# Four-layer residual block on eight cores: the rounded part of the output projection's weights written by converting DMAs

## The diff under test

The casts to `w_out.hi` on VectorE and ScalarE are gone. Instead, DMAs issued by GpSimd read the same weights from HBM a second time and write them converted to fp32r into `w_out_hi`, now a ring of three half steps (two chunks, 512 KB, each). The plain load into `w_out_st` stays, since the remainder needs the unrounded numbers; its ring has 4 slots instead of 5. In layer 1 VectorE and GpSimd make two remainders each per step (before: one and three); in layer 3 their division stays. The staging tile of layer 3's output adapter moves into a part of `kv_st`, with its gather later, and its split is made in two halves.

```diff
@@ -65,7 +65,10 @@
 
 
 W0_AT, WQKV1_AT, W2_AT, WQKV3_AT, WO3_AT = 0, 1, 1 + G, 2 + G, 2 + 2 * G
-IN_SLOTS, OUT_SLOTS = 8, 5
+IN_SLOTS, OUT_SLOTS = 8, 4
+
+
+ROUNDED = 3
 
 
 HI_HI, HI_LO, LO_HI = range(3)
@@ -175,7 +178,8 @@
         w_in_st = sb("w_in_st", [P, IN_SLOTS, PW])
         w_out_st = sb("w_out_st", [P, OUT_SLOTS, DM])
         w_in = pair("w_in", [P, 2, CH, PW])
-        w_out = pair("w_out", [P, CH, OW])
+        w_out_hi = sb("w_out_hi", [P, ROUNDED, 2, OW], F32R)
+        w_out_lo = sb("w_out_lo", [P, CH, OW], F32R)
         kv_st = sb("kv_st", [P, 2, CC, GPG * KVW])
         v = pair("v", [P, 2, NCH, HD])
         kT = pair("kT", [P, KEYS])
@@ -228,7 +232,8 @@
 
         b3_st, b3_hi, b3_lo = (kv_st[:].rearrange("p t c w -> p (t c w)")[:, i * PW:(i + 1) * PW] for i in range(3))
         b3_all = Pair(b3_hi.bitcast(F32R), b3_lo.bitcast(F32R))
-        ao_st = sb("ao_st", [P, G, HG * RANK3])
+        ao_st = kv_st[:].rearrange("p t c w -> p (t c w)")[:, 3 * PW:3 * PW + G * HG * RANK3]\
+            .rearrange("p (g w) -> p g w", g=G)
         o_low = sb("o_low", [P, RANK3])
         o_lowT = low[0:RANK3]
         warm = sb("warm", [P, 1])
@@ -253,8 +258,9 @@
         bias_in, norms_in = sem("bias_in"), sem("norms_in")
         w_in_arrived = [sem(f"w_in_arrived{i}") for i in range(IN_SLOTS)]
         w_out_arrived = [sem(f"w_out_arrived{i}") for i in range(OUT_SLOTS)]
-        w_in_hi, w_in_split, w_out_hi, w_out_split = (
-            [sem(f"{n}{c}") for c in range(CH)] for n in ("w_in_hi", "w_in_split", "w_out_hi", "w_out_split"))
+        w_in_hi, w_in_split, w_out_split = (
+            [sem(f"{n}{c}") for c in range(CH)] for n in ("w_in_hi", "w_in_split", "w_out_split"))
+        w_out_rounded = [sem(f"w_out_rounded{i}") for i in range(ROUNDED)]
         kv_in = [sem("kv_in0"), sem("kv_in1")]
         b3_placed = [sem("b3_placed0"), sem("b3_placed1")]
         b3_in, b3_zeroed, b3_hi_made, b3_split = (sem(n) for n in ("b3_in", "b3_zeroed", "b3_hi_made", "b3_split"))
@@ -314,22 +320,32 @@
                               w_in.hi[:, n % 2, c, 0:w].bitcast(F32), ALU.subtract)\
                .then_inc(w_in_split[c], 1)
 
-        def out_hi(eng, copy, m, c):
-
+        def out_source(m):
+            return d["wo1"][m] if m < G else d["wo3"][m - G]
+
+        def out_half(m, half):
+
+            k = 2 * m + half
+            return k % ROUNDED, 16 * (k // ROUNDED + 1)
+
+        def out_pair(m, c):
+            return Pair(w_out_hi[:, out_half(m, c // 2)[0], c % 2], w_out_lo[:, c])
+
+        def wait_out_hi(eng, m, c):
+            at, arrived = out_half(m, c // 2)
+            eng.wait_ge(w_out_rounded[at], arrived)
+
+        def out_lo(eng, ops, m, c):
+
+            slot, arrived = out_slot(m, c)
             if m > 0:
                 A, g = (A1, m - 1) if m <= G else (A3, m - 1 - G)
 
                 eng.wait_ge(A.out_done, HG * g + (HG if m == G - 1 else c + 1))
-            slot, arrived = out_slot(m, c)
+            wait_out_hi(eng, m, c)
             eng.wait_ge(w_out_arrived[slot], arrived)
-            copy(w_out.hi[:, c, 0:DM], w_out_st[:, slot]).then_inc(w_out_hi[c], 1)
-
-        def out_lo(eng, ops, m, c):
-
-            eng.wait_ge(w_out_hi[c], m + 1)
-            slot, _ = out_slot(m, c)
-            ops.tensor_tensor(w_out.lo[:, c, 0:DM], w_out_st[:, slot], w_out.hi[:, c, 0:DM].bitcast(F32),
-                              ALU.subtract).then_inc(w_out_split[c], 1)
+            w = out_pair(m, c)[:, 0:DM]
+            ops.tensor_tensor(w.lo, w_out_st[:, slot], w.hi.bitcast(F32), ALU.subtract).then_inc(w_out_split[c], 1)
 
         def three(outp, left, right, start, stop):
 
@@ -370,7 +386,7 @@
                     sp.dma_start(w_in_st[:, slot, 0:in_width(n)], src[:, c]).then_inc(w_in_arrived[slot], 16)
 
             def load_out(m):
-                src = d["wo1"][m] if m < G else d["wo3"][m - G]
+                src = out_source(m)
                 for c in range(CH):
                     slot, _ = out_slot(m, c)
                     k = m * CH + c - OUT_SLOTS
@@ -580,19 +596,24 @@
 
                     banks = ((po[:], 0, DM),) if cached else ((po[:, 0:OH], 0, OH), (po2, OH, OW))
                     n, in_stream = first_out + g, not cached and g == G - 1
-                    w, hi_made, split, entry = ((w_in[:, WO3_AT % 2], w_in_hi, w_in_split, WO3_AT) if in_stream else
-                                                (w_out, w_out_hi, w_out_split, n))
+                    split, entry = (w_in_split, WO3_AT) if in_stream else (w_out_split, n)
 
                     pe.wait_ge(A.o_lo if LO_HI in passes else A.o_hi, g + 1)
                     if not cached:
-                        pe.wait_ge(A.ao_split, g + 1)
+                        pe.wait_ge(A.ao_split, 2 * g + 2)
                     for h in heads:
                         o = oT[:, h * HD:(h + 1) * HD]
-                        pe.wait_ge((split if HI_LO in passes else hi_made)[h], entry + 1)
+                        if HI_LO in passes:
+                            pe.wait_ge(split[h], entry + 1)
+                        elif in_stream:
+                            pe.wait_ge(w_in_hi[h], entry + 1)
+                        else:
+                            wait_out_hi(pe, n, h)
+                        w = w_in[:, WO3_AT % 2, h] if in_stream else out_pair(n, h)
                         for i in passes:
                             left, right = ((o.hi, w.hi), (o.hi, w.lo), (o.lo, w.hi))[i]
                             for bank, lo, hi in banks:
-                                last = nc.tensor.matmul(bank, left, right[:, h, lo:hi],
+                                last = nc.tensor.matmul(bank, left, right[:, lo:hi],
                                                         start=(g == 0 and h == 0 and i == HI_HI),
                                                         stop=(done and g == G - 1 and h == HG - 1 and i == passes[-1]))
                         if done:
@@ -796,9 +817,6 @@
                 between = g > 0 and not last
                 if between:
                     in_hi(act, copy, g + 3, 3)
-                if last:
-                    out_hi(act, copy, g - 1, 2)
-                    out_hi(act, copy, g - 1, 3)
                 exp(A1, g, 0, KEYS)
                 exp(A1, g, 1, KEYS)
                 if not last:
@@ -867,8 +885,6 @@
                     in_hi(act, copy, WQKV3_AT + g + 3, 3)
                 act.wait_ge(A3.pv_done, g + 1)
                 copy(oT.hi[:], o_ps3).then_inc(A3.o_hi, 1)
-                if not last:
-                    out_hi(act, copy, G + g, 3)
 
             flip_hi(1)
             for c in range(2, CH):
@@ -1102,26 +1118,20 @@
 
             def step1(g):
                 last = g == G - 1
-                if g >= 1:
-                    for c in range(2):
-                        out_hi(dve, vec.tensor_copy, g - 1, c)
                 dve.wait_ge(A1.scale_done, g + 1)
                 least1(g, 0)
                 least1(g, 1)
                 if g >= 1:
                     lo_part(oT[:], o_ps1, A1.o_hi, g, A1.o_lo)
-                    if not last:
-                        out_hi(dve, vec.tensor_copy, g - 1, 2)
+                    out_lo(dve, vec, g - 1, 0)
                 if g == 0:
                     in_lo(dve, vec, g + 3, 2)
                 dve.wait_ge(A1.exp_done, HG * g + 2)
                 vec.reciprocal(recip[:, 0:2], denom[:, 0:2]).then_inc(A1.recip_done, 1)
-                if g >= 1 and not last:
-                    out_hi(dve, vec.tensor_copy, g - 1, 3)
                 least1(g, 2)
                 least1(g, 3)
                 if g >= 1:
-                    out_lo(dve, vec, g - 1, 0 if last else 3)
+                    out_lo(dve, vec, g - 1, 1)
                 if 0 < g and not last:
                     in_lo(dve, vec, g + 3, 2)
                 if g == 0:
@@ -1130,8 +1140,6 @@
                 vec.reciprocal(recip[:, 2:HG], denom[:, 2:HG]).then_inc(A1.recip_done, 1)
                 dve.wait_ge(A1.recip_done, 2 * g + 2)
                 normalise(vec, 3 if last else 2, HG).then_inc(A1.norm_done, 1)
-                if last:
-                    out_lo(dve, vec, g - 1, 1)
                 if not last:
                     norm_sums(g + 1)
                 if not last:
@@ -1142,8 +1150,6 @@
                         rope_sum1(g + 1)
                     if c == 4 and not last:
                         q_lo(g + 1)
-                    if last and c in (2, 4):
-                        out_hi(dve, vec.tensor_copy, g, c // 2 - 1)
                     if not last and c == 2:
                         keys_lo(g + 1)
                 if not last:
@@ -1151,23 +1157,25 @@
                     if g > 0:
                         in_lo(dve, vec, g + 3, 3)
                 else:
-                    out_hi(dve, vec.tensor_copy, g, 2)
                     out_lo(dve, vec, g, 0)
-                    out_hi(dve, vec.tensor_copy, g, 3)
 
             def split_ao(g):
 
```

(39 more changed lines are left out.)

## What the kernel has to compute

```python
x = x + L0(x)   # dense 512x512 + bias + rank-16 adapter
x = x + L1(x)   # attention: 32 query heads, 8 kv heads, head size 128, RMS norm, rope,
                # 512 cached keys in pages + 128 new keys, output projection Wo (4096x512)
x = x + L2(x)   # dense 512x512 + rank-32 adapter
x = x + L3(x)   # attention over the 128 tokens, causal mask, rope, rank-16 adapters on q, k, v and o,
                # output projection wo (4096x512)
...
# the output projection of layer 1 and of layer 3
o = o.reshape(bsz, seqlen, HQ * D)
return jnp.einsum('bse,de->bsd', o, Wo)
...
return lora_linear(o, wo, ao, bo, adapter_indices)
```

## Baseline

| what | before |
|---|---|
| median of 3 runs | 349.8 us (349.66 to 352.07) |
| profiled execution, span of its slowest core | 349.3 us (cores 342.8 to 349.3) |
| VectorE (DVE) busy | 304.6 us, 87% |
| TensorE (PE) busy | 276.3 us, 79% |
| GpSimd (POOL) busy | 251.9 us, 72% |
| ScalarE (ACT) busy | 193.3 us, 55% |
| chain that ended last | DVE 55%, PE 20%, issue 10%, ACT 6%, DMA 4% |
| one step in the middle of layer 1, and of layer 3 | 22.2 us, 14.6 us |
| DMA | 51.49 MB, mean 147 GB/s |

### Its profile

The page is one execution under the profiler, slowest core; times in us unless marked ns, Lnnn a source line. Parts: engine busy times, 40 slices in busy tenths (PEclk is TensorE's granted clock), DMA queues, the critical chain, the costliest instruction groups (busy, mean ns, idle before and its releaser), DMA issues.

```text
span 349.3 us, 4869 instructions; the slowest of 8 cores (342.8 to 349.3 us)
## 1 busy us (share of the span) xinstructions
PE 276.3 (79%) x1549; PEld 227.9 (65%) x1549; DVE 304.6 (87%) x578; ACT 193.3 (55%) x406; POOL 251.9 (72%) x230
## 2 busy tenths in 40 slices
PE   5678859978697787877888698967977859798685
PEld 4346748868486685765866475665866657697564
DVE  4498897999999999999999967697899999999772
ACT  2256685864846657556575553464756556465330
POOL 4465988799787996978979918455779668777520
PEclk9987998999999999999999988999989999699789
DMA  5999363707328064160540820299356667450200
GB/s 98 277 302 272 103 227 96 267 0 261 102 72 274 16 205 156 35 202 27 171 160 8 260 80 16 63 338 319 103 154 183 186 198 206 139 167 30 92 0 31
DMA packets 23963, 51.49 MB, mean 147 GB/s; under 512 B 3841, under 2 KB 4753, under 8 KB 23938
## 3 DMA queue, kind: packets, MB, share of 16 engines
q1 hardware_dynamic: 22322, 46.07, 43.7%
q0 software_dynamic: 1616, 5.11, 4.4%
HBM read 49.73 MB, written 0.26 MB: 143 GB/s over the span
## 4 chain that ended last, share of the span: by engine, by line
DVE 55%; PE 20%; issue 10%; ACT 6%; DMA 4%; POOL 2%; SPq 2%; DVEq 0%; ACTq 0%; POOLq 0%
DVE w_in_lo L313 10%; DVE probs L1098 6%; DVE rope_a L1059 6%; DVE w_out_hi L325 5%; DVE w_out_lo L331 5%; DVE rope_a L1049 4%; DMA w_in_st<-in_wqkv 4%; DVE pT_lo L944 3%; PE tp L441 3%; DVE probs L344 3%; DVE roped L1091 3%; PE po L595 2%; DVE oT_lo L944 2%; PE pq L336 2%; ACT probs L780 2%
## 5 line engine op out<-in xcount | busy, mean ns | idle before, releaser
L331 POOL TENSOR_TENSOR w_out_lo<-w_out_st,w_out_hi 128x512 fp32r<-128x512 f32 x41 | 58.1, 1436 | 27.7 <-DVE w_out_hi L325 27.5
L313 POOL TENSOR_TENSOR w_in_lo<-w_in_st,w_in_hi 128x768 fp32r<-128x768 f32 (+1 forms) x36 | 66.9, 1876 | 9.7 <-ACT w_in_hi L735 9.7
L735 ACT ACTIVATE w_in_hi<-w_in_st 128x768 fp32r<-128x768 f32 (+1 forms) x72 | 56.5, 810 | 10.3 <-DMA w_in_st<-in_wqkv 7.8
L313 DVE TENSOR_TENSOR w_in_lo<-w_in_st,w_in_hi 128x768 fp32r<-128x768 f32 (+1 forms) x40 | 56.6, 1420 | 1.5 <-ACT w_in_hi L735 1.4
L780 ACT ACTIVATE probs<-probs,neg_max 128x640 f32<-128x640 f32 (+1 forms) x64 | 38.8, 608 | 27.1 <-DVE neg_max L1098 18.3
L735 ACT ACTIVATE pT_hi<-tp 128x512 fp32r<-128x512 f32 x40 | 23.2, 599 | 30.8 <-PE tp L441 30.7
L325 DVE CAST w_out_hi<-w_out_st 128x512 fp32r<-128x512 f32 x51 | 39.7, 815 | 0.0
L944 DVE TENSOR_TENSOR pT_lo<-tp,pT_hi 128x512 fp32r<-128x512 f32 x40 | 26.9, 685 | 10.1 <-ACT pT_hi L735 10.1
L336 PE MATMUL pq<-pT_hi,v_hi 128*128 128x512 f32 x40 | 19.0, 474 | 13.9 <-DVE pT_lo L944 13.9
L1098 DVE CUSTOM_DVE_ANT_0 probs<-sc,mask,rstd 128x640 f32<-128x640 f32 x32 | 26.9, 874 | 2.4 <-PE sc L568 2.4
L472 PE MATMUL pq<-w_in_hi,xT_hi 128*128 128x512 f32 x64 | 27.8, 435 | 1.2 <-ACT xT_hi L735 1.1
(11 more groups left out here) (208 smaller groups left out, 824.0 us busy)
## 6 DMA issues: line engine op xcount, KB each, us to landing
w_in_st<-in_wqkv SPq DMA_DIRECT2D x64, 384.0 KB, 5.3
w_out_st<-in_wo SPq DMA_DIRECT2D x60, 256.0 KB, 3.8
w_in_st<-in_w SPq DMA_DIRECT2D x8, 256.0 KB, 4.7
w_in_st<-in_wo SPq DMA_DIRECT2D x4, 256.0 KB, 3.1
b<-kv_st SPq DMA_DIRECT2D x24, 40.0 KB, 2.5
b<-kv_st SPq DMA_DIRECT2D x24, 8.0 KB, 2.5
x<-in_x SPq DMA_DIRECT2D x1, 256.0 KB, 5.0
kv_st<-in_kv,rows POOLq DMA_INDIRECT x16, 5.7
```

The lines of the kernel that those rows point to most:

```text
L313: ops.tensor_tensor(w_in.lo[:, n % 2, c, 0:w], w_in_st[:, slot, 0:w], w_in.hi[:, n % 2, c, 0:w].bitcast(F32), ALU.subtract)\
L331: ops.tensor_tensor(w_out.lo[:, c, 0:DM], w_out_st[:, slot], w_out.hi[:, c, 0:DM].bitcast(F32), ALU.subtract).then_inc(w_out_split[c], 1)
L735: return nc.scalar.activation(o, i, ACT.Copy, **kw)
```

## Measured

The kernel takes 375.3 us (371.82 to 377.21), the kernel before beside it 350.4 us. The kernel is slower by 25 us, where +8 us had been forecast. The profiled execution took 376.13 us, with a span of 374.4 us on its slowest core.

A forecast was written before the change was run, and what follows sets the result against it. VectorE seemed to bound both loops, GpSimd close behind; after the change GpSimd's work plus a 6 us landing sets each step: +22 us, less a guessed 1 us in each of 13 steps, gives 358 us, range 342 to 372.

The forecast's parts named there:

- the landing time: Converting load of 512 KB in GpSimd's cycle, every step: estimated 6 us, from a 256 KB gather's 5.7 us.
- GpSimd's own work: GpSimd's work per step besides the landing: layer 1 18.5 us with gathers, 16.4 without; layer 3 10.6; 1 us taken back.
- the sum: Layer 1: +2.3 us in four steps, +0.2 in three; layer 3: +2.0 in six; 1 us taken back in each of 13.
- the freed VectorE: Casts gone, one remainder added: frees 2 to 3 us of VectorE per layer-1 step, about 1 us per layer-3 step.
- The strongest way to be wrong: Landing only 4 to 4.5 us: GpSimd no longer holds the steps, VectorE's savings come through in layer 1, about 342 us.

## Afterwards

### Why the prediction was right in its mechanism and too low in its size

**The main cause.** GpSimd works its list in order. The converting load of a step's second half is issued at the end of one step and waited for at the start of the next, so its landing time stands in GpSimd's own cycle. GpSimd's idle time before the remainders of `w_out` rose from 27.7 to 71.3 us, in 15 waits. With only the order of the two issues turned, so that the awaited load goes second, that idle time grew to 112.8 us and the kernel from 375.3 to 413.9 us. With only the issue moved ahead of GpSimd's other work in layer 1, the part up to layer 2's sum fell from 233.5 to 221.0 us, where it had been 219.6 us before the change; the whole kernel took 367.3 us, 8 us less than with the change as it stands. So 12.5 of layer 1's 13.9 us are shown to be this wait: the second read of the weights and the smaller ring stayed as they were. The smaller ring alone, in the kernel before, cost nothing (351.2 us). Layer 3's 11.5 us are explained only in part, as told below.

**The step that failed: the landing time.** The prediction read the gather of 256 KB from the same engine (5.7 us) and estimated 6 us for the 512 KB of a converting load. The 30 loads landed after 4.5 to 11.6 us, median 8.0 (slowest core). From the first issue to the remainder that waits it took 8.2 us on average over steps and cores in layer 1, and 6.4 us in layer 3: 2.2 us too little in each of seven steps, and 0.4 us in the others. The row had half the bytes and was the median of a wide spread (3.9 to 11.2 us), and the estimate took no account of when the load goes out: at the end of a step, when plain loads of the next weights are under way too. Both count. With the issue moved earlier in both layers, the same 512 KB landed after a median of 5.9 us; with half the bytes on top of that in layer 3, that layer's median fell from 5.6 to 3.9 us. In one landing (275.57 to 283.37 us) the core's DMA engines moved 255 to 407 GB/s from 278.6 us on. The Trainium skill, page "DMA: Bandwidth & Descriptors", section "Anatomy of one DMA — SWDGE (gpsimd) path", fits a DMA of GpSimd's queue as 2.0 us plus its bytes at 436 GB/s, which would be 3.2 us here, an estimate; no load of this kind in the trace of the changed kernel is that fast.

**Too high: GpSimd's own work.** The prediction put it at 18.5 us in a layer-1 step with gathers and took 1 us back, 17.5 us. Measured on the slowest core are 16.2 to 16.8 us (24.96 us of a step less 8.15 us from issue to remainder is 16.8). Where VectorE has less to do, GpSimd's two rope products take 1.40 instead of 2.56 us; `v_lo`, the instruction that the prediction had named, still took 2.0 us in these steps. In layer 3 its 10.6 less 1 us was nearly right: 17.38 us of a step less 7.80 is 9.6, and the other steps give 8.4 to 9.3.

**What the sum left out: the ends of the layers.** Inside the layers the two errors largely cancelled, which was luck. The six intervals from one waiting remainder to the next took 139.6 us in layer 1 and 93.5 us in layer 3 (medians over the cores); the prediction's terms, GpSimd's work plus 6 us of landing, give 134.7 us (three steps of 23.5 with gathers, three of 21.4 without) and 93.6 us (six of 15.6). So only about 5 us of the miss of 17 (25 instead of 8) lie there. The sum compared every step with one from the middle of a layer, 22.2 or 14.6 us; layer 1's six intervals had taken 131.1 us, not 133.2. And in layer 1 the first remainder that waits moved from 61.3 to 68.6 us: nearly a whole landing entered GpSimd's list at once, 7.3 us, where the sum had 1.3 us for a step. In layer 3 the same remainder moved from about 24.6 to 28.3 us after layer 2's sum, and the sum of the prediction had nothing for it.

**Right: the freed VectorE saves little by itself.** The prediction put it at 2 to 3 us in a step of layer 1 and at 1 us in layer 3, not to be had while GpSimd holds the step. With nearly all the casts moved to ScalarE and no converting load, the kernel took 343.3 us where the kernel before took 352.0 us, 8.7 us less, from 39.7 us of casts on VectorE. VectorE's busy time fell by 25.2 us only, since other instructions of its list became longer (two remainders took 2.75 and 2.86 us where 0.68 and 0.94 had been), and its idle time grew by 15.5 us. With the converting loads and their issue moved earlier in both layers, VectorE was even busier than before the change (310.1 us beside 304.6) without the casts: there a remainder of `w_in` ended 0.8 us after a run of three GpSimd instructions. The Trainium skill, page "SBUF — State Buffer", section "SBUF: two separate sides", says that VectorE with two SBUF inputs and a GpSimd instruction that reads SBUF hold a shared pair of ports one at a time, each for a whole instruction. The traces agree, and show more: the wait can last over several GpSimd instructions in a row (4.22 us for an instruction of 0.95).

**Layer 3 is settled only in part.** In the changed kernel the landing is what its steps wait for: GpSimd's rope products come late, VectorE waits 13.6 us for them and TensorE 12.4 us for VectorE, beside a loss of 11.5 us. But hiding the landing gave only little of it back. With the load issued earlier in layer 3 too, its part grew by 5 us against the early issue in layer 1 alone (the timed runs, 368.6 and 367.3 us, hardly differ); VectorE's remainder of `w_in` then took up to 5.7 us beside GpSimd's work, and half the converting bytes changed nothing (368.8 us). With the early issue in layer 1 alone and GpSimd's rope work of layer 3 put ahead of the two waiting remainders, layer 3's part fell by 2 us (363.2 us in all), and other loads came late; with half the converting bytes it fell by another 5.5 us (358.5 us). So in layer 3 three limits lie close together: the wait for the landing, the traffic of the second read, and the clash of VectorE and GpSimd. How the loss divides between them in the changed kernel itself is open.

**The strongest way to be wrong** that the prediction named, a landing time of 4 to 4.5 us, did not come about: the fastest of the 30 loads landed after 4.5 us.

### What to carry to other kernels

When work is replaced by a DMA, look where its issue and the wait for it stand in the list of one in-order engine: the whole landing time between them is that engine's idle time, in every step, and the same load issued a few instructions earlier may cost little, as in layer 1 here (221.0 us beside 219.6). A sum by steps needs a term for the first step too, where nothing is given back against the landing. Take its landing time from a load of the same size, from the same queue and at the same moment of the step, not from a smaller load in a quieter one.

When casts are taken from VectorE, look at what GpSimd does at that moment: an engine shown as busy may be waiting for the other, and freed time then comes back as longer instructions. Here the casts moved into ScalarE's list gained 8.7 us, while the casts by DMA lost 25.

### What the runs showed of the hardware that was not expected

VectorE's remainder of 128x768 from SBUF took 0.95 us where GpSimd paused and up to 5.72 us where GpSimd worked without a pause; with the issue moved earlier in both layers, one that started at 101.68 us ended at 105.90 us only, after a run of three GpSimd instructions without a pause (100.19 to 105.08 us): it did not get in between them. That is not so each time: in the kernel before, one that started at 123.53 us took 2.06 us and ended while GpSimd's next instruction, `v_lo`, took 2.00 us instead of 1.30. On VectorE's row the wait counts as busy.

On the slowest cores TensorE's busy time grew by 15 us (276.3 to 291.5) for the same 1549 matmuls, and the granted clock in the part up to layer 2's sum was lower, 0.84 of full speed instead of 0.96. That is a difference between the two cores shown, and not shown to be a part of the loss. In the kernel before, six of the eight cores were granted 0.80 to 0.85 in the first 217 us, with TensorE busy for 184 to 189 us, and came to the end of this part at 217.9 to 220.2 us; the two cores at 0.98 and 0.96, busy for 173 and 172 us, came to it at 217.7 and 221.8 us. Core 2 and core 4 of the kernel before (us; busy time of PE, PEld, DVE, ACT and POOL; granted clock, DMA share, GB/s):

```profile
0.00:217.00 217.00, 187.53 (x933) 155.75 (x934) 190.44 (x365) 127.49 (x240) 170.18 (x162) 0.80 0.52 148
```

```profile
0.00:217.00 217.00, 172.63 (x945) 141.41 (x945) 193.55 (x367) 127.53 (x241) 170.04 (x162) 0.98 0.52 149
```

With the issue moved earlier, a layer-1 step took as long at 0.83 as at 1.00. First the run with the early issue in layer 1 only, then the one with it in both layers:

```profile
84.85:106.77 21.92, 19.81 (x105) 17.03 (x104) 20.64 (x37) 14.09 (x28) 19.38 (x17) 0.83 0.75 192
```

```profile
97.21:119.18 21.97, 18.04 (x105) 15.15 (x106) 21.07 (x37) 14.01 (x27) 19.43 (x18) 1.00 0.80 190
```

TensorE's work was slower at the lower clock, 19.81 instead of 18.04 us, but it did not set the step.
